# Multiplying dtx by B for two tiles of a selective scan in one VectorE operation

### What does this kernel compute?

```python
def step(h, inp):
    x_t, dt_t, B_t, C_t = inp
    dA = jnp.exp(dt_t[..., None] * A)
    h = dA * h + (dt_t * x_t)[..., None] * B_t[:, :, None, :]
    y = jnp.einsum('bgpn,bgn->bgp', h, C_t)
    return (h, y)
```

### Which lines change?

VectorE's product with B takes tiles w and w + 1 (w even) in one operation over both PSUM banks, with B broadcast over the pair; where w + 1 is one of GpSimd's tiles it takes w alone. TensorE spreads dtx for tiles w + 2 and w + 3 together in step w (w even), GpSimd's tiles too; they were spread one tile ahead, and GpSimd's four steps ahead. The ring `dtxB` has 6 slots in place of 5.

```diff
-    BRING, LEAD = 5, 3
+    BRING, LEAD = 6, 3
...
-    for w in range(1, TILES_ALL):
-        SPREADS[w - 1 - LEAD if pooled(w) else w - 1].append(w)
-    ORDER = [0] + [w for step in SPREADS for w in step]
+    for w in range(2, TILES_ALL):
+        SPREADS[w - w % 2 - 2].append(w)
+    ORDER = [0, 1] + [w for step in SPREADS for w in step]
...
-    by_dve = lambda w: sum(not pooled(v) for v in range(w + 1))
+    by_dve = lambda w: w // 2 + 1
...
-                    if pooled(w):
+                    if w % 2:
                         return
-                    dve.wait_ge(dtx_ready, POSITION[w] + 1)
+                    tiles = 1 if pooled(w + 1) else 2
+                    dve.wait_ge(dtx_ready, POSITION[w] + tiles)
                     if w >= BRING:
-                        dve.wait_ge(scanned, w - BRING + 1)
-                    nc.vector.tensor_tensor(dtxB[:, w % BRING], dtx_ps[:, POSITION[w] % 2], B_in[:, it % 2], ALU.mult).then_inc(b_done, 1)
+                        dve.wait_ge(scanned, w + tiles - BRING)
+                    slot = w % BRING
+                    nc.vector.tensor_tensor(dtxB[:, slot:slot + tiles], dtx_ps[:, 0:tiles],
+                                            B_in[:, it % 2, :].unsqueeze(1).broadcast_to([P, tiles, TT]), ALU.mult).then_inc(b_done, 1)
...
                 spread_dtx(0)
+                spread_dtx(1)
                 spread_dt(0)
```

### Where does the old version spend its time?

How to read it: one execution, slowest core, us unless ns; L and a number is a source line. 1 busy time by engine, 2 the same in 40 slices (tenths; PEclk the granted TensorE clock), 3 DMA queues, 4 the chain that set the end, 5 groups by cost and what they waited for, 6 DMA issues and landing times. The chain is left out here.

```text
span 855.3 us, 10316 instructions; the slowest of 8 cores (844.4 to 855.3 us)
## 1 busy us (share of the span) xinstructions
PE 773.9 (90%) x3342; PEld 412.0 (48%) x3342; DVE 705.4 (82%) x906; ACT 450.1 (53%) x749; POOL 589.9 (69%) x478
## 2 busy tenths in 40 slices
PE   3799889989988987989899898999999999999998
PEld 2544334434432223223232323878877787655555
DVE  5799999999999898799999999956883662756765
ACT  4565475766566546656666665443353321354462
POOL 3079879989989988788889897624445390265363
PEclk9879878969875697799999999999999999999999
DMA  8233653455257381071160405534741399256001
GB/s 244 67 87 92 155 137 75 146 121 119 94 136 196 99 183 51 0 161 49 50 135 25 148 1 156 180 118 109 223 126 38 99 245 254 58 106 177 3 2 50
DMA packets 70773, 96.51 MB, mean 113 GB/s; under 512 B 7232, under 2 KB 30016, under 8 KB 70720
## 3 DMA queue, kind: packets, MB, share of 16 engines
q1 hardware_dynamic: 70720, 95.86, 42.1%
HBM read 67.20 MB, written 24.90 MB: 108 GB/s over the span
## 5 line engine op out<-in xcount | busy, mean ns | idle before, releaser
L544 POOL TENSOR_TENSOR s_hc<-s_h,s_C_in 128x512 f32<-128x512 f32 x256 | 325.1, 1291 | 62.4 <-DVE s_h L902 55.0
L749 ACT ACTIVATE s_dt_ps<-s_dt_ps,s_negA 128x512 f32<-128x512 f32 x256 | 167.1, 660 | 123.0 <-PE s_dt_ps L1075 118.6
L902 DVE TENSOR_TENSOR_SCAN s_h<-s_dt_ps,s_carry,s_dtxB 128x512 f32<-128x512 f32 x128 | 161.2, 1272 | 4.7 <-issue 2.8
L885 DVE TENSOR_TENSOR s_dtxB<-four_banks,s_B_in 128x512 f32<-128x512 f32 x224 | 150.3, 671 | 17.2 <-PE four_banks L1094 12.2
L1075 PE MATMUL s_dt_ps<-s_both_in,s_spread 64*128 64x512 f32 x252 | 140.0, 560 | 19.0 <-DVE s_h L902 19.0
L902 DVE TENSOR_TENSOR_SCAN s_h<-s_dt_ps,s_dtxB 128x512 f32<-128x512 f32 x128 | 155.3, 1214 | 0.6 <-DVE s_dtxB L885 0.6
L1094 PE MATMUL four_banks<-s_both_in,s_spread 64*128 64x512 f32 x252 | 128.2, 539 | 26.9 <-DVE s_dtxB L885 26.4
L1094 PEld LDWEIGHTS four_banks<-s_both_in,s_spread 64*128 64x128 f32 x252 | 48.6, 208 | 153.0 <-DVE s_dtxB L885 78.4
L1497 POOL TENSOR_TENSOR s_w_tail<-s_raw,s_w_head 128x512 fp32r<-128x512 f32 x39 | 57.2, 1496 | 64.7 <-ACT s_w_head L1384 64.7
L1075 PEld LDWEIGHTS s_dt_ps<-s_both_in,s_spread 64*128 64x128 f32 x252 | 51.7, 206 | 70.1 <-DVE s_h L902 64.3
L1141 PE MATMUL four_banks<-s_u,s_softplus 128*128 128x512 f32 x144 | 83.1, 660 | 0.8 <-ACT s_u L689 0.8
(11 more groups left out here) (370 smaller groups left out, 1489.7 us busy)
## 6 DMA issues: line engine op xcount, KB each, us to landing
both_s<-s_parts SPq DMA_DIRECT2D x28, 256.0 KB, 3.1
s_both_in<-both_s SPq DMA_DIRECT2D x28, 256.0 KB, 6.2
s_C_in<-C_s SPq DMA_DIRECT2D x28, 256.0 KB, 7.8
s_k_stack<-k_s SPq DMA_DIRECT2D x24, 256.0 KB, 6.2
k_s<-s_kq_out SPq DMA_DIRECT2D x8, 512.0 KB, 4.5
s_raw<-gate_w SPq DMA_DIRECT2D x13, 256.0 KB, 3.2
s_raw<-up_w SPq DMA_DIRECT2D x13, 256.0 KB, 3.6
s_raw<-down_w SPq DMA_DIRECT2D x13, 256.0 KB, 4.3
```

The lines of the kernel that those rows point to most:

```text
L544: nc.gpsimd.tensor_tensor(hc[:, w % 8], h[:, w % 8], C_in[:, it % 2, v % 4], ALU.mult).then_inc(multiplied, 1)
L749: nc.scalar.activation(decay(w), decay(w), ACT.Exp, scale=negA[:, i:i + 1]).then_inc(exp_done, 1)
L885: nc.vector.tensor_tensor(dtxB[:, w % BRING], dtx_ps[:, POSITION[w] % 2], B_in[:, it % 2], ALU.mult).then_inc(b_done, 1)
L902: nc.vector.tensor_tensor_scan(h[:, w % 8], decay(w), dtxB[:, w % BRING], start, ALU.mult, ALU.add).then_inc(scanned, 1)
```

### How fast was the old version?

| what | value |
|---|---|
| time, median of 3 runs | 858.68 us (857.64 to 860.06) |
| the profiled execution's own time, and its span | 857.06 us, 855.3 us |
| TensorE matmul, busy | 773.9 us (90%) |
| VectorE, busy | 705.4 us (82%) |
| GpSimd, busy | 589.9 us (69%) |
| ScalarE, busy | 450.1 us (53%) |
| VectorE idle ahead of the product with B | 17.2 us, of it 12.2 us for TensorE's spreading of dtx |
| mean granted TensorE clock, slowest core | 0.918 |

### Did it help?

Run time went up by 3.6%.

The changed kernel takes 888.89 us (median of 5 runs, 888.12 to 892.44), against 858.95 us for the kernel before on the same chip. The ratio is 1.036, 95% interval 1.0335 to 1.0386: about 30 us slower, where 2 us were forecast. The profiled execution's span is 888.3 us. Some executions of any of these kernels show a lower granted clock on the cores of one die and take some per cent longer; every ratio here is taken from the others alone.

A forecast was written before the change was run, and what follows sets the result against it. VectorE was taken to set the scan's pace, TensorE close behind. Some 4 us freed mostly turn into waits for TensorE, and lowered clock costs 5 to 8 us more: net about 2 us longer, 861 us expected, between 853 and 871.

The forecast's parts named there:

- three outcomes: Whole kernel: faster by over 0.3%, chance 0.28; within 0.3%, chance 0.26; slower by over 0.3%, chance 0.46.
- What the joined operation itself gives: VectorE's product with B: a pair frees about 0.04 us; 96 pairs give some 4 us, 13 us at the very most.
- a single product's record: VectorE's 512-column product: a record of 0.68 us, beside 2.29 us for one of 2048 columns.
- some 25 pairs at 0.2 to 0.4 us each: Stretches at a lowered clock: waits for TensorE cost 5 to 8 us more.
- The refill of the two banks: TensorE's dtx spreads: both banks come free together, with 2.3 us to refill both, against about 2.8 us for one before.
- three steps of TensorE for a pair in place of two: TensorE's spreads of dtx and dt: the third step costs about 0.3 us at full clock, 0.79 us at the low one.
- The freed time: VectorE's path: the some 4 us freed by joining mostly turn into waits for TensorE.
- the 100 us or so at low clock: TensorE's lowered-clock stretches: some 25 pairs fall there, costing 5 to 8 us more.

### Why the prediction failed in size, and in its reason

It said "slower" as the likeliest of three outcomes, with 2 us; the change cost 30. That the direction was right is partly luck, since it came from a term that was not what cost the time. The main cause is ScalarE. Nine times in the second half of the sequence it stops making exponentials to load the Silu table, do one Silu and load the exponential's table again (a Silu block, 3.2 us), and VectorE's scans now run out of finished exponentials there. About 24 of the 30 us are gone when these blocks are taken out of both kernels.

**What the joined operation itself gives.** The forecast was a record of 1.21 us and about 4 us gained in all, since most of the per-operation cost is hidden between neighbours. The record is 1.201 us. But the 4 us never reached the end: with each pair's product split in two again, and all else of the change kept, the kernel took 884.67 us, no more than the 889 us with it joined. Smaller slips: a single product's record is 0.67 us, not 0.68, and some 25 pairs at 0.2 to 0.4 us each make 5 to 10 us, not 5 to 8; neither changes the outcome.

**The refill of the two banks.** The prediction let the loss come from here: both banks free together, 2.3 us to refill them, three steps of TensorE for a pair in place of two, 5 to 8 us lost at low clock. This step was wrong as the main term. VectorE's idle time ahead of the product grew only from 17.2 to 18.8 us on the slowest cores, and not at all in the mean of the 8 cores (15.3 and 15.0 us). With the nine Silu blocks taken out and the joint release kept, VectorE was busy for 50.00 of 50.00 us from 400 to 450 us. The freed time did turn into waits, as forecast, but ahead of the scans: those of the second half waited for 27.4 us in place of 4.7.

**What was left out: ScalarE.** The prediction has no term for the exponentials or for ScalarE, which was busy for only 53% of the span; it put them at nothing without a reason. This is the main cause of the measured outcome: in the second half of the sequence ScalarE reaches its Silu blocks with less finished ahead. Each block takes 3.2 us, in which no exponential is made. Before the change VectorE had two scans and two products to fill the one at 412 us, and it stalled for 0.25 to 0.86 us a block, 4.4 us for nine. After it, it stalled for 1.1 to 3.2 us, 19.1 us for nine. Taking the blocks out brought the changed kernel from 1.036 times the kernel before to 0.999, and the kernel before only to 0.991: about 24 of the 30 us hang on the blocks, some 7 do not. The Trainium skill, "ScalarE: Activation LUTs", section "What ACT_TABLE_LOAD costs", gives about 1.28 us for a table load; the trace agrees, with 1.28 us each. It adds about 1.38 us of drain to each; here the Silu's 0.60 us and the next load follow within 0.02 us, so the measurement decides: 3.2 us a block.

**Why ScalarE came later.** One piece is shown. For GpSimd's tiles ScalarE copies dtx out of PSUM, in its own order between two exponentials. Before, that bank was filled a step earlier. Now it waits for the joint product, and ScalarE idles ahead of the copies for 46.1 us in all, where it idled for 25.3. Moving copy and GpSimd product one step later took that idle time away and brought the ratio from 1.036 to 1.0206 and the stalls to 12.2 us. Where the moved copy came to stand right ahead of a block, the stall stayed as it was (1.87 us against 1.81). Issuing dt ahead of the pair of dtx on TensorE changed nothing (ratio 1.0348). That leaves some 17 us over the kernel before, of which the first half of the sequence has 4 or 5. How the rest divides between the copy's own time and the clumped order of products and scans wasn't tried, so the cause of this part stays open.

**The clock.** The prediction took the 100 us or so at low clock as given by the kernel before. They were not: the mean clock over 350 to 560 us fell from 0.999 to 0.881. Behind a stall of 2.90 us TensorE idled for 1.76 us, and the granted clock was 0.50 (1.2 GHz) from 420 to 436 us. The Trainium skill, "TensorE: Matmul & The Clock Gate", section "HAM oscillation — how this bites in real kernels", describes such swings between half and full clock in kernels whose TensorE waits between bursts; the trace agrees in kind. Direct stalls grew by 14.7 us on the slowest core; the second half grew by 23.9 us in the mean. The 9 us between them fit the low stretches (from 420 to 436 us VectorE was busy for 12.09 of 16 us), but no run separated them.

**The first half.** It lost 4.5 us. The trace of the slowest core shows 9.4 us of scans waiting between 40 and 290 us, where the kernel before has 0.6 us. With pairs in the first half alone the kernel was 0.74% slower (interval 0.49 to 0.98), but in that run most of the extra lay in the second half (234.5 us against 229.3) and little in the first (249.7 us against 248.5), and it ran on a chip where the kernel before is itself longer than in the traced execution (864.66 us against 857.06), so the 0.74% are no price of the first half. That the scans wait for ScalarE again, behind its softplus operations, was only read, not tried.

### What carries over to other kernels?

Before joining two operations, list every engine that waits for what they release, and follow each to its consumer; an engine that is busy half of the time can hold the path for a moment through one long block in its own order. Ask how much finished work stands ahead of the longest such block (here 3.2 us), since a schedule that clumps work or delays one input by a microsecond spends that reserve. Where TensorE runs close to its limit at full clock, as here, count a stall twice: once for itself, and once for the stretch at 1.2 GHz that may follow (16 us of it here, behind a stall of 2.90 us).

### What did the runs show that was not expected?

Not every idle time of TensorE brought the clock down: with the copy moved, idle times of 2.0 us stood at three blocks, and it fell behind two of them (at 385 and 505 us) and stayed at 1.00 behind the third (at 448 us). And joining two products of 0.67 us into one of 1.20 us, with starts 0.05 us closer for a pair (1.11 us from product to scan at 159 us, against 2 x 0.58), gained nothing that could be measured, in a kernel where VectorE is busy for over 95% of such stretches (77.18 of 80 us).
